# The second layer's experts, computed over all rows or in 39 gathered blocks

## The diff under test

The second layer's experts are gathered too: 39 blocks of 128 rows of one expert. Routing of each batch (`chain1`) runs between the attention's rounds from round 5 on, the last batch's behind them, with 10 steps for each batch, the last four for the writes of its rows to `s1`. For each block SP reads the rows, and from a packed array the expert's up weights, biases and down weights in one transfer of 128 x 1156 floats, into one of 4 slots. The products take the operands unsplit as float32. The Fourier stage of the first two batches, and the third layer's routing of the first batch, now follow the blocks; that of the other two is between the third layer's chunks. The two DRAM buffers are filled with zeros in 20 transfers (13 before, for one buffer). The splits of the second layer's weights are gone.

```diff
+E1, F1 = 8, 512
+NB1 = 2 * B * S // 128 + E1 - 1
+ROWS1 = 128 * 138
+PACK1 = F1 + 4 + 128 + F1
+WS = 4
-XE = 15
-XL = 8
+D1 = dict(mom=0, scl=0, xt=1, logits=2, shift=3, exp=3, top=4, cum=4, slots=5, scatter=6)
+D1_BASE = [5, 9, 13, 16]
+D1_END = D1_BASE[3] + D1["scatter"] + TB
+XE = 12
+XL = 6
...
 # SP
+            for j in range(NB1):
+                if j >= XE:
+                    sp.wait_ge(d_ye[j % XE], 16 * (j // XE))
+                if j >= XL:
+                    sp.wait_ge(q["xet_ps"], j - XL + 1)
+                row = sp.value_load(tabi[0:1, 128 + j:129 + j], min_val=1, max_val=ROWS1 - 128)
+                sp.dma_start(xe3[:, j % XE, :], s1[bass.ds(row, 128), :]).then_inc(d_xe[j % XL], 16)
+                if j >= WS:
+                    sp.wait_ge(q["ye3_done"], j - WS + 1)
+                e = sp.value_load(tabi[0:1, j:j + 1], min_val=0, max_val=E1 - 1)
+                sp.dma_start(w1s[j % WS], a["pack1"][bass.ds(e, 1), :, :].rearrange("a p n -> p (a n)")).then_inc(d_w1[j % WS], 16)
...
 # ScalarE
+            def gelu1(j):
+                act.wait_ge(q["up1_ps"], j + 1)
+                if j >= 3:
+                    act.wait_ge(q["dn3_ps"], j - 2)
+                for c in range(4):
+                    last = act.activation(hb[:, j % 3, 128 * c:128 * c + 128], G[j % 2][:, 128 * c:128 * c + 128],
+                                          ACT.Gelu_apprx_tanh, bias=w1s[j % WS][:, F1 + c:F1 + c + 1])
+                last.then_inc(q["ge1_done"], 1)
...
 # TensorE
+            def up1(j):
+                pe.wait_ge(q["xet_sb"], j + 1)
+                pe.wait_ge(d_w1[j % WS], 16 * (j // WS + 1))
+                if j >= 2:
+                    pe.wait_ge(q["ge1_done"], j - 1)
+                for c in range(4):
+                    last = mm(G[j % 2][:, 128 * c:128 * c + 128], w1s[j % WS][:, 128 * c:128 * c + 128], xe1t[:, j % 2, :], True, True)
+                last.then_inc(q["up1_ps"], 1)
+
+            def down1(j):
+                pe.wait_ge(q["ge1_done"], j + 1)
+                if j >= 2:
+                    pe.wait_ge(q["ye3_done"], j - 1)
+                for c in range(4):
+                    last = mm((U[1], ACC)[j % 2][:, 0:128], hb[:, j % 3, 128 * c:128 * c + 128],
+                              w1s[j % WS][:, F1 + 132 + 128 * c:F1 + 260 + 128 * c], c == 0, c == 3)
+                last.then_inc(q["dn3_ps"], 1)
...
+                elif s == 3:
+                    for g in range(D1_BASE[3], D1_END):
+                        chain1(g)
+                        spectrum1(g)
+                    pe.wait_ge(q["tabi_done"], 1)
+                    pe.wait_ge(q["w_sb"], 6)
+                    for i in range(NB1 + 2):
+                        if i < NB1:
+                            rows_t1(i)
+                        if 0 <= i - 1 < NB1:
+                            up1(i - 1)
+                        if 0 <= i - 2 < NB1:
+                            down1(i - 2)
+                    transform(0)
+                    inverse(0)
+                    transform(1)
+                    xt_in(5, 0)
+                    logits(2, 0)
+                    inverse(1)
+                    running(0)
+                    comb_in(2, 0)
...
 # VectorE
+            def result1(j):
+                dve.wait_ge(q["dn3_ps"], j + 1)
+                r = xe3[:, j % XE, 0:128]
+                link(dve.tensor_tensor(r, (U[1], ACC)[j % 2][:, 0:128], w1s[j % WS][:, F1 + 4:F1 + 132], ALU.add))
+                dve.tensor_scalar(r, r, xe3[:, j % XE, 129:130], None, ALU.mult).then_inc(q["ye3_done"], 1)
...
+                    for i in range(NB1 + 2):
+                        if i < NB1:
+                            rows_copy1(i)
+                        if 0 <= i - 2 < NB1:
+                            result1(i - 2)
+                    combine1(0)
+                    moments(4, 0)
+                    combine1(1)
+                    scale_rows(4, 0)
+                    split_halves(0)
+                    moments(4, 1)
+                    combine1(2)
+                    filter_products(0)
+                    scale_rows(4, 1)
+                    split_halves(1)
+                    combine1(3)
+                    fft_update(0)
+                    moments(5, 0)
+                    filter_products(1)
+                    scale_rows(5, 0)
+                    lo_x(2, 0)
+                    route_scores(2, 0)
+                    ...
```

More of the change, by code:

```diff
@@ L119, in moe3_constants, with pack_layer1 @@
     return c
+def pack_layer1(w_fc, b_fc, w_proj, b_proj):
+    c = np.zeros((E1, 128, PACK1), np.float32)
+    c[:, :, 0:F1] = w_fc
+    c[:, :, F1:F1 + 4] = np.reshape(b_fc, (E1, 4, 128)).transpose(0, 2, 1)
+    c[:, :, F1 + 4:F1 + 132] = np.reshape(b_proj, (E1, 1, 128))
+    c[:, :, F1 + 132:PACK1] = np.reshape(w_proj, (E1, 4, 128, 128)).transpose(0, 2, 1, 3).reshape(E1, 128, F1)
+    return c
 class Chain:
@@ L131, in link, with build @@
         self.eng.wait_ge(self.sem, self.n)
-def build(nc, a, out, s3, y3, stages=8):
+def build(nc, a, out, s1, s3, y3, stages=8):
     with ExitStack() as ctx:
@@ L227, in build @@
+        d_w1 = [sem(f"d_w1_{i}") for i in range(WS)]
         d_xe = [sem(f"d_xe{i}") for i in range(XL)]
         d_ye = [sem(f"d_ye{i}") for i in range(XE)]
-        d_y = [sem(f"d_y{b}") for b in range(B)]
         d_x = [sem(f"d_x{b}") for b in range(B)]
         d_stage = [sem(f"d_stage{i}") for i in range(2)]
[L232 to L239, removed]
@@ L338, in quads_nat @@
             r = []
[L339 to L343, removed]
             if layer == 2:
@@ L377, in quad @@
                 return 48, 3, 0
-            layer = 1 if r < QBASE[2] else 2 if r < QBASE[3] else 3
+            layer = 2 if r < QBASE[3] else 3
             return QN[layer][r - QBASE[layer]][1:] + (layer,)
[L383 to L386, removed]
+        NORMS = [(s, b) for s in range(3) for b in range(B)] + [(4, 0), (4, 1), (5, 0), (5, 1), (4, 2), (5, 2), (4, 3), (5, 3)]
+        UPDATES = [(s, b) for s in range(4) for b in range(B)] + [(4, 0), (4, 1), (4, 2), (5, 0), (4, 3), (5, 1), (5, 2), (5, 3)]
         X_ORDER = [n for n in NORMS if n[0] != 4]
@@ L399, in xn_rows @@
         def xn_rows(s, b):
-            return TB * (2 if s == 4 else b % 2)
-        def low_on(l, c):
-            return "dve" if l == 1 and c % 4 == 3 else "pool"
+            return TB * (b % 2)
         def wait_low(eng, k):
-            l = max(n for n in range(4) if CB[n] <= k)
-            if l == 2:
+            if k >= CB[2]:
                 eng.wait_ge(q["down_done"], k + 1)
[L412 to L417, removed]
             else:
-                eng.wait_ge(q["hlo_pool"], k + 1 - on_dve)
+                eng.wait_ge(q["hlo_pool"], k + 1)
         def hnum(l, b, c):
-            return CB[l] + b * NC[l] + c - (B * NC[2] if l == 3 else 0)
+            return CB[l] + b * NC[l] + c
         def fnum(l, b):
-            return 4 * l + b + 1
+            return 4 * (l // 2) + b + 1
         def knum(l, b, c):
             return CB[l] + b * NC[l] + c
-        def softmax_num(l, b):
-            return b if l == 1 else 16 + b
         NORM_AT, OUT_AT, XN_AT, ADD_AT, XHI_AT, XLO_AT, SCORE_AT = 0, 2, 3, 3, 5, 6, 8
@@ L445, in build @@
         AHEAD = 3
-        TAP_AT, PE_TAP, TAPW_AT, PE_SPEC = 7, 7, 11, 8
         def fft_steps(l, b):
[L454 to L457, removed]
+            if l == 2 and b < 2:
+                return 2 + b, (4, 7, 8, 11, 10, 13)
             return None, (None,) * 6
[L462 to L475, removed]
         @block.sync
@@ L490, in _ @@
                 sp.dma_start(x[:, TB * b:TB * b + TB, :], a["x"][b].rearrange("(k p) d -> p k d", p=128)).then_inc(d_x[b], 16)
+            sp.dma_start(moe3[:, :], a["moe3"]).then_inc(d_moe3, 16)
+            sp.dma_start(rw3, a["L3_ffn_router_w"]).then_inc(d_moe3, 16)
             for r in range(NQ):
-                if r == QBASE[2]:
-                    sp.wait_ge(q["x_done"], x_num(2, 3))
-                    sp.dma_start(dft, a["consts"][:, C_DFT:].rearrange("p (m h) -> p m h", m=N_DFT)).then_inc(d_dft, 16)
+                if r == NQ0:
+                    sp.wait_ge(q["zp_set"], 2)
+                    for rows, s in ((ROWS1 // 128, s1), (ROWS3 // 128, s3)):
+                        flat = s.rearrange("(p r) c -> p (r c)", p=128)
+                        for z in range(0, rows, ZCHUNK):
+                            n = min(ZCHUNK, rows - z)
+                            dst = flat[:, ROW3 * z:ROW3 * (z + n)].rearrange("p (r c) -> p r c", c=ZR * ROW3)
+                            sp.dma_start(dst, zpat.unsqueeze(1).broadcast_to([128, n // ZR, ZR * ROW3])).then_inc(d_zero, 16)
                 if r >= 2:
@@ L508, in _ @@
                 sp.dma_start(dst, src).then_inc(d_stage[r % 2], 16)
[L509 to L525, removed]
+            sp.wait_ge(q["x_done"], x_num(2, 3))
```

(190 more changed lines are left out.)

538 lines of the change are left out of this document (225 added, 313 removed).

## What the kernel has to compute

```python
# second layer: 8 experts, 128 -> 512 -> 128, two chosen for each row
logits = xf @ router_w.T
probs = softmax(logits)
topk_probs, topk_idx = top_k(probs, 2)
topk_probs = topk_probs / sum(topk_probs)
combine = zeros((N, E)).at[arange(N)[:, None], topk_idx].add(topk_probs)
h = gelu_new(einsum('nc,ech->neh', xf, w_fc) + b_fc)
out = einsum('neh,ehc->nec', h, w_proj) + b_proj
y = einsum('nec,ne->nc', out, combine)

# third layer's mixing: along the 512 rows
y_f = rfft(q, axis=1) * transpose(w_f, (0, 2, 1))
y = irfft(y_f, n=512, axis=1)
```

## Where the time went without the edit

| | |
|---|---|
| time, median of 3 runs | 1008.73 us (1004.59 to 1011.96) |
| profiled execution: own time, span | 994.9 us, 993.1 us |
| TensorE matmul busy | 866.9 us, 87% of the span |
| VectorE, ScalarE, GpSimd busy | 654.7, 476.5, 473.7 us |
| chain that ended last | TensorE 56%, VectorE 23%, issue 7%, GpSimd 6% |
| DMA, mean over the span | 47 GB/s, 46.70 MB |

### One profiled run, no edit

One profiled execution on the slowest core, in us unless ns is written; L12 is line 12 of the kernel. 1 busy time (PEld: TensorE's weight loads), 2 busy tenths in 40 slices (PEclk: granted clock), 3 DMA queues, 4 the chain that ended last, 5 costly groups with the idle time before them and its releaser, 6 DMA issues.

```text
span 993.1 us, 13719 instructions
## 1 busy us (share of the span) xinstructions
PE 866.9 (87%) x4007; PEld 593.8 (60%) x4007; DVE 654.7 (66%) x1807; ACT 476.5 (48%) x905; POOL 473.7 (48%) x425
## 2 busy tenths in 40 slices
PE   3899969898989699799989999989998988797885
PEld 2377846666666366566766766656554554455663
DVE  4256678889898577557776675878677754453554
ACT  0034324544445333467757667665665656322331
POOL 2000015656567343265576656546544666253662
PEclk9999979999999979999999999999999999899998
DMA  4012305252520000200000000023000000012324
GB/s 121 1 43 54 98 1 193 82 202 86 187 79 11 0 1 1 64 11 1 12 6 6 12 0 6 1 58 105 1 0 1 12 15 11 9 36 67 98 61 128
DMA packets 62002, 46.70 MB, mean 47 GB/s; under 512 B 20691, under 2 KB 57954, under 8 KB 61800
## 3 DMA queue, kind: packets, MB, share of 16 engines
q1 hardware_dynamic: 56688, 41.21, 14.0%
q0 software_dynamic: 2528, 4.27, 1.3%
q10 hardware_dynamic: 2712, 0.33, 0.2%
HBM read 22.03 MB, written 24.74 MB: 47 GB/s over the span
## 4 chain that ended last, share of the span: by engine, by line
PE 56%; DVE 23%; issue 7%; POOL 6%; ACT 4%; ACTq 1%; DMA 1%; SPq 1%; DVEq 0%; POOLq 0%
PE psum L1113 50%; DVE hb L2107 2%; POOL h_lo L640 2%; DVE xn L1763 2%; DVE hb L2108 1%; DVE hb L2101 1%; PE psum L1504 1%; ACTq L784 1%; POOL s L686 1%; POOL rstd L598 1%; DVE mr L1859 1%; ACT h_hi L873 1%; PE psum L1185 1%; DVE stats L1750 1%; DVE hb L2105 1%
## 5 line engine op out<-in xcount | busy, mean ns | idle before, releaser
L640 POOL TENSOR_TENSOR h_lo<-hb,h_hi 128x512 fp32r<-128x512 f32 x164 | 210.8, 1290 | 216.6 <-ACT h_hi L873 215.1
L873 ACT ACTIVATE h_hi<-hb 128x512 fp32r<-128x512 f32 x196 | 122.7, 626 | 76.4 <-DVE hb L2108 51.7
L1113 PE MATMUL psum<-xt_hi,wa_hi 128*128 128x512 f32 x272 | 127.4, 468 | 17.9 <-DVE hb L2108 14.0
L2101 DVE TENSOR_TENSOR hb<-hb,psum 128x512 f32<-128x512 f32 x128 | 86.9, 685 | 60.3 <-ACT hb L852 55.4
L855 ACT ACTIVATE hb<-psum 128x512 f32<-128x512 f32 x136 | 80.8, 594 | 67.1 <-PE psum L1113 67.0
L852 ACT ACTIVATE hb<-psum,bfc 128x512 f32<-128x512 f32 x128 | 87.6, 685 | 52.0 <-PE psum L1113 50.9
L1113 PE MATMUL psum<-xt_lo,wa_hi 128*128 128x512 f32 x272 | 107.4, 395 | 0.0
L635 POOL TENSOR_TENSOR hb<-hb,wsb 128x512 f32<-128x512 f32 x64 | 82.1, 1283 | 49.0 <-DVE hb L2105 44.5
L1113 PEld LDWEIGHTS psum<-xt_hi,wa_hi 128*128 128x128 f32 x272 | 51.8, 190 | 41.8 <-DVE hb L2108 21.6
L598 POOL TENSOR_TENSOR rstd<-veps,neghalf 128x4 f32<-128x4 f32 x24 | 24.2, 1009 | 104.9 <-DVE veps L1755 104.1
L2105 DVE TENSOR_TENSOR hb<-hb,psum 128x512 f32<-128x512 f32 x68 | 46.0, 684 | 41.1 <-ACT hb L855 28.1
(11 more groups left out here) (371 smaller groups left out, 1989.5 us busy)
## 6 DMA issues: line engine op xcount, KB each, us to landing
s<-l_lo SPq DMA_DIRECT2D x13, 1386.0 KB, 6.9
xn<-s SPq DMA_DIRECT2D x47, 66.0 KB, 1.9
stage<-in_L_ffn_w_fc SPq DMA_DIRECT2D x8, 256.0 KB, 3.0
stage<-in_L_ffn_w_proj SPq DMA_DIRECT2D x8, 256.0 KB, 3.1
stage<-in_L_ffn_W SPq DMA_DIRECT2D x12, 128.0 KB, 2.4
const<-in_consts SPq DMA_DIRECT2D x1, 1152.0 KB, 6.6
x<-in_x SPq DMA_DIRECT2D x4, 256.0 KB, 3.4
stage<-in_L_ffn_expert_gate SPq DMA_DIRECT2D x4, 256.0 KB, 3.4
```

The lines of the kernel that those rows point to most:

```text
L640: pool.tensor_tensor(h_lo[:, k % 3, :], hb[:, k % 4, :], h_hi[:, k % 3, :].bitcast(F32), ALU.subtract).then_inc(q["hlo_pool"], 1)
L873: act.activation(h_hi[:, k % 3, :], hb[:, k % 4, :], ACT.Copy).then_inc(q["hhi_done"], 1)
L1113: return pe.matmul(o, l, r, start=start, stop=stop, skip_group_check=True)
L2101: dve.tensor_tensor(h, h, W[(k // 4) % 2][:, :], ALU.mult).then_inc(q["h_done"], 1)
```

## Timing with the edit

Change in run time: -3.1%.

The changed kernel takes 975.57 us (median of 4 runs, 971.02 to 979.57) against 1006.66 us (median of 4, 1001.68 to 1011.96): a ratio of 0.9689 with a 95% interval of 0.9619 to 0.9759, so 31 us less. Ratios are of the fast executions alone and medians of all, so that a ratio need not be the quotient of the two medians beside it.

A forecast was written before the change was run, and what follows sets the result against it. The prediction took TensorE to bound the dense experts and transfers to pace the new blocks; 18 + 40 + 117 + 15 + 45 + 5 = 240 us against 258 us, 18 us less, gave 990 us, range 955 to 1022 us.

The forecast's parts named there:

- the likeliest case: Whole kernel: 990 us predicted, range 955 to 1022 us; faster by over 1% was given 0.62.
- a series of bare stretches: Second layer's experts: routing, blocks, return and Fourier stage follow one another without overlap, 240 us against 258 us.
- TensorE was said to bound the dense experts: Second layer before the change: 128 chunks with six split products each hold the chain of waits, 258 us.
- The dense stage: Second layer's experts before the change, read as 411.0 us to 668.9 us, 258 us in all.
- Routing in the attention's rounds: Routing of three batches joins the attention's rounds, where VectorE already works about 70% of the time: 18 us.
- Routing alone behind it: The last batch's routing runs alone, eight row writes taking 10 us, with small steps before them: 40 us.
- The blocks: Second layer's 39 gathered blocks: transfers set the pace at 2.9 us each, 113 us, with 4 us to fill.
- The forecast's way to the other side: Blocks: four slots leave transfer latency exposed, 3.7 us a block, 31 us more, 1022 us; slower by over 1% had 0.20.
- A block on TensorE: Eight float32 products of a block take 1.9 us, with the transpose about 2.2 us.
- The results' return: After the blocks, from the last result write to the last read's end: about 15 us.
- The Fourier stage and routing behind the blocks: Fourier stage of two batches and the first routing lie bare after the blocks, mostly on VectorE: 45 us.
- The third layer: The third layer carries 5 us more after the change.

## Afterwards

### Why the prediction was right in its direction, and where its steps failed

The main cause of the measured 31 us: each row now goes through two experts in 39 blocks of 128 rows, which take 118 us, where all rows went through all eight in 128 chunks. With the routing before the blocks and the Fourier stage behind them, bare now, the second layer's experts take 206 us from the attention's last update of `x` to the third layer's first product, where the dense form took 253 us. Of these 47 us, 12 go to routing between the attention's rounds and 8 to the third layer, which carries one more batch of the Fourier stage. TensorE is busy 118 us between the two marks, where it was busy 236 us. The direction, and the way there (a series of bare stretches, together somewhat shorter than the dense stage), came as forecast; the time, 975.6 us, lies 14 us below the likeliest case of 990 us and inside 955 to 1022 us.

Point by point:

- TensorE was said to bound the dense experts. This failed in part: it is not TensorE alone. With two thirds of their products left out the kernel before took 1002.97 us against 1005.15 us, ratio 0.9993 (0.9962 to 1.0023). TensorE had been busy 236 of 253 us, with 58% of the stage's chain of waits; now it had 24%, and its waits for GpSimd's low halves grew from 3.5 to 26.7 us in 150 us. So a chain over four engines stands close behind TensorE. That nothing at all was gained, the trace puts in part down to the clock, which fell from 0.98 to 0.67: chunks that ran at full clock took 1.61 us instead of 1.88 us, those at half clock 1.80 us instead of 1.84 us. Even at full clock a chunk gave back 0.27 us of the 0.9 us of products taken from it. The forecast's sum did not suffer, as it took the whole stage's length from the trace.
- The dense stage was put at 258 us; between the marks it is 253 us. The end had been read 4 us into the third layer.
- Routing in the attention's rounds: 18 us forecast, 12 us measured. Routing alone behind it: 40 us forecast, 41 us measured.
- The blocks: 2.9 us each and 117 us were forecast, 2.93 us and 118 us measured, but for a partly wrong reason. The forecast put the transfers' rate at the base, 2.7 us by 268 GB/s, and the turnaround of the four weight slots as 0.2 us on top, with no row for the 0.2 us; that the sum came so close is in part luck. With a fifth weight slot the pace fell to 2.39 us, at 299 to 314 GB/s, below that supposed floor, and the time by 21 us; with half the bytes in each weight transfer it fell only to 2.61 us. Four slots in a turnaround of 11.7 us (4 x 2.93 us; one slot followed in the trace took 12.3 us) set it. The forecast's way to the other side, four slots that leave the transfers' latency exposed, had the right mechanism, at 3.7 us a block instead of 2.93 us.
- A block on TensorE: 2.2 us forecast, 1.99 us measured when only the first four blocks fetched weights.
- The results' return: 15 us forecast, 7 us measured (582.7 to 589.6 us). The forecast waited for the last read; the first batch's sum needs only the first two.
- The Fourier stage and routing behind the blocks: 45 us forecast, 41 us measured. The third layer: 5 us forecast, 8 us measured.
- Not foreseen: the fourth layer's loop of 47 blocks, which the change gives 12 result slots and 6 load counts instead of 15 and 8. In the changed kernel it took 76.2 us, and 75.5 to 78.8 us in the four runs that varied its weights or rows; in the kernel before 66.1 us, with a third of the second layer's products 72.0 us, and with the smaller numbers of slots 74.4 us. These smaller numbers alone left the time of the kernel before where it was (ratio 0.9989). Why the loop is somewhat slower, and why it varies, stays open.

Added up, the terms were forecast at 240 us and measured at 227 us (12 + 41 + 118 + 7 + 41 + 8), against 253 us: 27 us less by the stages (26.9 us unrounded), 18 us by the forecast. The timed runs give 31 us, with an interval of 24 to 38 us (0.9619 to 0.9759).

The Trainium skill, "Perfetto Trace Analysis", section "Identifying the Most-Contended Engine", says that TensorE's busy share is no good measure of how close it is to its limit. This case is in line with it and does not prove it: TensorE was busy 93% of the dense stage, and with two thirds of the products left out the time did not move, but the clock fell too. Its section "Optimization Strategy" says that the same gap repeating on the engine that should be saturated can mean too few buffers for the next tile. The blocks agree: TensorE stood still in most of them (24 waits for rows in the 32 blocks between 480 and 575 us), 2.93 us for 1.99 us of work, and a fifth weight slot took 0.54 us of it away.

### What to carry to other kernels

Where a loop refills a few slots, measure one slot's way from result to result and divide by the slots: if that is the pace, try another slot before fewer bytes or another order of issue (here a fifth slot gave 21 us, half the bytes 10 us, and rows issued earlier nothing). An engine that is busy 93% of a stage need not bound it alone; leave out most of its work once, and read the granted clock beside the time, as here the clock fell with the work and seems to have hidden part of the gain. And an execution that was profiled may be an outlier: compare its own time with the timed runs before a difference of two profiles is taken for the result.

### What the runs showed of the hardware

TensorE's clock took back part of the busy time that the missing products saved: with a third of them the granted clock in the second layer's experts was 0.67 instead of 0.98, and 0.57 in its lowest 50 us. Of the two levels, 1.2 and 2.4 GHz, that is the lower one for about two thirds of the stage, in which TensorE waited between products. By an estimate from the trace the products left out are worth about 118 us (512 of them, 0.23 us apart), and TensorE's busy time in the stage fell by 55 us only, from 236 to 181 us. In the changed kernel's two bare stretches, routing alone and what follows the blocks, where TensorE is busy a third of the time, the clock is 0.61.

Transfers went faster than the 268 GB/s that the trace of before showed in its busiest 10 us: 299 to 314 GB/s in the blocks with five weight slots, mostly weights read from DRAM, and 327 to 333 GB/s when the two buffers were filled with zeros, as the changed kernel's page shows for 40 slices of the span:

```profile
GB/s 124 1 33 54 183 333 332 327 7 1 1 1 0 1 22 27 23 82 41 225 254 254 243 167 86 1 0 1 1 162 9 15 11 12 15 45 77 76 53 130
```
